# Four-layer graph network, first layer: the last four tiles' degrees from folded columns, the last chunk's products in feature halves

## What was changed

The first layer's order of work changes. The first twelve tiles (six pairs) go through chunks 0 to 2 only in the loop. Their six products with the last chunk follow behind it, each cut into two feature halves: first all six with feature half 0, then all six with half 1. The last four tiles' degrees no longer come from natural tiles: VectorE adds up the eight pairs of the last chunk of adjT (`fold`), TensorE sums the result over the partitions (`degrees`), and VectorE reads it back. Natural tiles 12 to 15 are not loaded, and natural tile 11 is summed on ScalarE instead of VectorE. The two pairs of the last chunk that belong to the last four tiles are loaded ahead of the other ending pairs. The products of those last four tiles end the layer, chunk by chunk. There are six buffers for high parts instead of four, two of them in T0, and the natural-row loads of the second layer wait for all products of the first.

```diff
-PAIRS0 = 4
+PAIRS0 = 6
...
-        pairs0 = [(m, c) for m in range(NP - 2) for c in range(NC)]
-        pairs0 += [(NP - 2, 0), (NP - 2, 1), (NP - 1, 0), (NP - 1, 1)]
-        pairs0 += [(m, c) for c in range(2, NC) for m in (NP - 2, NP - 1)]
+        LASTC = NC - 1
+        pairs0 = [(m, c) for m in range(NP - 2) for c in range(LASTC)]
+        HALVED = len(pairs0)
+        pairs0 += [(m, LASTC) for m in range(NP - 2)]
+        ENDING = len(pairs0)
+        pairs0 += [(m, c) for c in range(NC) for m in (NP - 2, NP - 1)]
+        loads0 = list(range(ENDING)) + [len(pairs0) - 2, len(pairs0) - 1] + list(range(ENDING, len(pairs0) - 2))
+        load_index = {n: i for i, n in enumerate(loads0)}
+        folded = list(range(HALVED, ENDING)) + [len(pairs0) - 2, len(pairs0) - 1]
+        TT = ring[:, 0:2, :]
...
# SyncE, loads
+            for m in range(1, NP - 2):
+                load_pair(3 * m)
+                load_pair(3 * m + 1)
+                if m < NP - 3:
+                    load_natural(2 * m + 2)
+                load_pair(3 * m + 2)
+                if m < NP - 3:
+                    load_natural(2 * m + 3)
+                    load_x(m + 1)
...
+                if m >= NP - 4:
+                    load_pair(HALVED + 2 * (m - NP + 4))
+                    load_pair(HALVED + 2 * (m - NP + 4) + 1)
+            for n in range(HALVED + 4, ENDING):
+                load_pair(n)
+            load_pair(len(pairs0) - 2)
+            load_pair(len(pairs0) - 1)
             load_x(NP - 2)
             load_x(NP - 1)
...
# ScalarE
-            for m in range(1, NP - 2):
+            for m in range(1, NP - 3):
                 scale_pair(m)
-                high(4 * m)
-                high(4 * m + 1)
-                high(4 * m + 2)
+                high(3 * m)
+                high(3 * m + 1)
                 sum_natural(2 * m + 2)
-                high(4 * m + 3)
...
+                high(3 * m + 2)
+                if m == NP - 4:
+                    sum_natural(2 * m + 3)
+            scale_pair(NP - 3)
+            for n in range(3 * (NP - 3), ENDING + 2):
+                high(n)
             scale_pair(NP - 2)
...
# TensorE
+            def half_product(n, k):
+
+                m, c = pairs0[n]
+                pe.wait_ge(low0, n + 1)
+                fc = slice(k * P, k * P + P)
+                for r in range(2):
+                    jt = 2 * m + r
+                    pe.wait_ge(features0, jt + 1)
+                    for i, (u, w) in enumerate(((UH, mh(n)), (UH, ML0[:, slot(n), :, :]), (UL, mh(n)))):
+                        last = pe.matmul(PS[:, 2 * c + k, :], u[:, jt, fc], w[:, r, :],
+                                         start=(jt == 0 and i == 0), stop=(jt == NT - 1 and i == 2))
+                return last
...
+            def degrees():
+
+                pe.wait_ge(deg_summed, 1)
+                for j in range(TC):
+                    last = pe.matmul(PS[:, 7, j:j + 1], TT[:, 0, j * P:j * P + P], ones[:, 0:1],
+                                     start=True, stop=True)
+                last.then_inc(deg_out, 1)
...
-            product(1)
-            product(2)
+            for n in range(1, HALVED):
+                product(n)
+            for n in range(HALVED, ENDING - 1):
+                half_product(n, 0)
             pe.wait_ge(gw_made, 1)
-            for n in range(3, last_pair[1] + 2):
+            degrees()
+            half_product(ENDING - 1, 0)
+            pe.wait_ge(deg_read, NP - 1)
+            for n in range(HALVED, ENDING):
+                half_product(n, 1).then_inc(done0, 1)
+            for n in range(ENDING, last_pair[1] + 1):
                 product(n)
             pe.wait_ge(w0_split, 1)
             rows(0)
+            product(last_pair[2] - 1)
             product(last_pair[2])
             rows(1)
...
# VectorE
+            def fold(i):
+
+                n = folded[i]
+                v.wait_ge(pair_loaded[slot(n)], 16 * pair_turn(n) + 16)
+                if i == 1:
+                    steps(v.tensor_tensor(TT, A[:, slot(folded[0]), :, :], A[:, slot(n), :, :], ALU.add))
+                if i > 1:
+                    steps.wait()
+                    steps(v.tensor_tensor(TT, TT, A[:, slot(n), :, :], ALU.add))
+
+            def fold_halves():
+
+                steps.wait()
+                v.tensor_tensor(TT[:, 0, :], TT[:, 0, :], TT[:, 1, :], ALU.add).then_inc(deg_summed, 1)
+
+            def folded_degrees():
+
+                t = slice(NT - TC, NT)
+                v.wait_ge(deg_out, 1)
+                steps(v.tensor_copy(deg[:, t], PS[:, 7, 0:TC]))
+                v.tensor_scalar(dis[:, t], PS[:, 7, 0:TC], EPS_DEG, None, ALU.add).then_inc(deg_read, 1)
...
-            for m in range(1, NP - 2):
+            for m in range(1, NP - 3):
                 split_pair(m)
-                low(4 * m)
-                low(4 * m + 1)
-                low(4 * m + 2)
-                sum_natural(2 * m + 3)
+                low(3 * m)
+                low(3 * m + 1)
+                if m < NP - 4:
+                    sum_natural(2 * m + 3)
+                else:
+                    fold(0)
+                    fold(1)
+                low(3 * m + 2)
                 natural_pair(m + 1)
-                low(4 * m + 3)
...
+            split_pair(NP - 3)
+            for n in range(3 * (NP - 3), HALVED):
+                low(n)
+            fold(2)
+            fold(3)
+            low(HALVED)
+            low(HALVED + 1)
+            fold(4)
+            low(HALVED + 2)
+            fold(5)
+            low(HALVED + 3)
+            fold(6)
+            fold(7)
+            fold_halves()
+            low(HALVED + 4)
+            low(HALVED + 5)
+            folded_degrees()
+            low(ENDING)
             split_pair(NP - 2)
...
# SyncE, second layer's loads
+            sp.wait_ge(done0, len(pairs0))
```

## What the kernel has to compute

```python
def _L0_gnn_ref(x, adj, W, b):                  # x: 2048 x 256, adj: 2048 x 2048, float32
    deg = adj.sum(axis=1)
    dis = (deg + 1e-8) ** (-0.5)
    h = (dis[:, None] * adj * dis[None, :]) @ x
    return h @ W.T + b
...
x = _layernorm(x + _L0_gnn_ref(x, adj, L0_gnn_W, L0_gnn_b), axis=-1)
x = _layernorm(x + _L1_gnn_ref(x, adj, ...), axis=-1)   # attention, then layers 2 and 3
...
```

## Baseline

| what | value |
|---|---|
| median of 3 runs | 665.77 us (665.72 to 666.42) |
| the profiled execution: its own time | 665.51 us |
| the profiled execution: span | 663.2 us |
| TensorE matmul busy (PE) | 630.4 us, 95% of the span |
| VectorE busy (DVE) | 560.9 us, 85% |
| ScalarE busy (ACT) | 396.7 us, 60% |
| loaded from memory | 88.74 MB over the whole span |
| one low part, VectorE, 128x1024 (L527) | 1252 ns mean, 32 of them |
| one high part, ScalarE, 128x1024 (L368) | 1052 ns mean, 32 of them |

### Profiler output for the unedited kernel

One profiled execution on the slowest core, in us unless ns is written; L12 is line 12 of the kernel. 1 busy time (PEld: TensorE's weight loads), 2 busy tenths in 40 slices (PEclk: granted clock), 3 DMA queues, 4 the chain that ended last, 5 costly groups with the idle time before them and its releaser, 6 DMA issues.

```text
span 663.2 us, 9874 instructions
## 1 busy us (share of the span) xinstructions
PE 630.4 (95%) x3648; PEld 547.9 (83%) x3648; DVE 560.9 (85%) x991; ACT 396.7 (60%) x636; POOL 133.0 (20%) x147
## 2 busy tenths in 40 slices
PE   1999989999999999999998999999999999999996
PEld 1887768888899999999986778888888878888896
DVE  4677679788888999999989999889989987967666
ACT  4565464554555656565789989688688436434320
POOL 0031340253034333444246000000100110100001
PEclk9999979999999999999999999999999999999999
DMA  8999991000313123223242332212212253283501
GB/s 328 400 400 398 404 377 77 1 2 1 128 64 125 68 76 117 86 106 127 65 134 67 116 107 95 96 65 95 96 62 66 66 213 126 88 292 132 187 1 63
DMA packets 39118, 91.46 MB, mean 138 GB/s; under 512 B 3616, under 2 KB 10400, under 8 KB 34976
## 3 DMA queue, kind: packets, MB, share of 16 engines
q1 hardware_dynamic: 39072, 90.85, 38.4%
HBM read 88.74 MB, written 2.10 MB: 137 GB/s over the span
## 4 chain that ended last, share of the span: by engine, by line
PE 64%; DVE 17%; issue 11%; POOL 4%; ACT 2%; DMA 1%; SPq 0%; POOLq 0%; DVEq 0%; ACTq 0%
PE PS L162 21%; PE PS L812 10%; PE PS L1577 9%; PE PS L176 7%; PE PS L781 7%; PE PS L799 3%; PE PS L1591 3%; POOL X L345 2%; DVE WL L994 1%; PE PS L785 1%; DMA A<-adjT 1%; DVE Zacc L1745 1%; DVE EL L1683 1%; DVE EM L1675 1%; DVE ring L983 1%
## 5 line engine op out<-in xcount | busy, mean ns | idle before, releaser
L162 PE MATMUL PS<-MH,UH 128*128 128x512 f32 x256 | 104.5, 408 | 19.8 <-DVE UL L520 13.3
L162 PE MATMUL PS<-MH,UL 128*128 128x512 f32 x256 | 102.3, 400 | 0.0
L162 PE MATMUL PS<-ML,UH 128*128 128x512 f32 x256 | 102.1, 399 | 0.0
L162 PEld LDWEIGHTS PS<-MH,UH 128*128 128x128 f32 x256 | 49.3, 192 | 34.2 <-issue 14.2
L883 ACT ACTIVATE WH<-PS 128x512 fp32r<-128x512 f32 x64 | 37.7, 595 | 64.5 <-PE PS L799 64.4
L203 POOL TENSOR_TENSOR rstd<-rstd,mhalf 128x4 f32<-128x4 f32 (+1 forms) x9 | 12.5, 1386 | 285.6 <-DVE rstd L198 285.6
L1339 ACT ACTIVATE MH<-ring 128x1024 fp32r<-128x1024 f32 x32 | 33.8, 1059 | 51.1 <-PE PS L1577 34.3
L955 POOL TENSOR_TENSOR row_dots<-X,GW 128x256 f32<-128x256 f32 x64 | 52.7, 853 | 55.7 <-DVE X L1028 41.4
L162 PEld LDWEIGHTS PS<-MH,UL 128*128 128x128 f32 x256 | 49.2, 192 | 11.8
L162 PEld LDWEIGHTS PS<-ML,UH 128*128 128x128 f32 x256 | 49.4, 193 | 10.6
L812 PE MATMUL PS<-UH,WH 128*128 128x256 f32 x192 | 56.0, 292 | 0.3 <-DVE WL L994 0.3
(11 more groups left out here) (208 smaller groups left out, 1843.7 us busy)
## 6 DMA issues: line engine op xcount, KB each, us to landing
natural<-adj SPq DMA_DIRECT2D x16, 1024.0 KB, 14.0
A<-adjT SPq DMA_DIRECT2D x32, 512.0 KB, 13.3
ring<-adj SPq DMA_DIRECT2D x16, 1024.0 KB, 4.8
ring<-adjT SPq DMA_DIRECT2D x32, 512.0 KB, 3.6
ring<-adjT SPq DMA_DIRECT2D x16, 1024.0 KB, 5.6
X<-x SPq DMA_DIRECT2D x8, 256.0 KB, 14.0
out<-X SPq DMA_DIRECT2D x3, 512.0 KB, 3.5
out<-X SPq DMA_DIRECT2D x2, 256.0 KB, 2.2
```

What stands on the lines that cost most here:

```text
L162: last = pe.matmul(PS[:, bank + k, :], u[:, jt, fc], m, start=(jt == 0 and n == 0), stop=(jt == NT - 1 and n == 2))
```

## A guess before measuring

Loads bound the kernel where the change acts, with DMA full at about 400 GB/s. Product 15 near 71 plus 52.5 us gave 123.3, with 3 us for folds 126.5, against 119.4 before: 673.0 us, range 666.5 to 679.0.

## Timing with the edit

The edit cost 1.2% of the run time.

The changed kernel takes 673.71 us (median; 673.3 to 673.95) against 665.75 us before (665.65 to 666.42): a ratio of 1.012, 95% interval 1.0108 to 1.0133. The span of the profiled execution went from 663.2 to 671.4 us, and all of the difference lies in the first layer: the second row product ended at 113.9 us before and ends at 122.15 us now, 8.3 us later, and what stands behind it moved along. Products are numbered from 0 in the order of the changed kernel: 15 to 17 are the pass of tiles 10 and 11, 18 to 23 the six deferred ones, 24 to 31 those of the last four tiles.

A forecast was written before the change was run, and what follows sets the result against it.

The forecast's parts named there:

- The loop is paced by the loads, and three products a pass do not cover them.: First layer's loop: a pass loads 3.75 MB, 9.8 us, against three products, 8.2 us, so TensorE starves early.
- The degrees of tiles 10 and 11 come at about 66.8: VectorE in the first layer: loads alone would give 63.3, but the first fold stands ahead and waits for later-queued pairs.
- product 15 starts near 71: First layer, TensorE: root, scaling, split and one low part take some 4 us after the degrees of tiles 10 and 11.
- 17 products and two row products behind that, 52.5 us: First layer, behind product 15's start: products at 2.75 us and row products at 2.89 us, reaching 123.3.
- 3 us for folds between the low parts: First layer's half products: remaining folds, 1.25 us each, delay low parts wanted every 1.4 us; layer ends at 126.5.
- The layers behind move along: Stages behind the first layer: they shift with its end, 7 us later, giving 673 us.
- The counter-case: First layer: folds delay nothing, features come 3 us sooner, layer ends 116.5, 663 us; faster by over 0.2% given 0.18.

## Looking back

### Why the prediction was right

The main cause of the 8 us is the deferral. The change takes 4 MB of loads away, but the degrees of tiles 10 and 11, the last that rest on natural rows, come only 2.6 us sooner (roots at 65.97 for 68.56), and five products more, 13.7 us of TensorE, stand behind them, because the six products with the last chunk were moved to behind the loop. With those six put back into the loop, whole, and the folds kept, the kernel took 663.55 us, 10.2 less than the change. In the deferred order the folds (VectorE's sums over the last chunk) cost as well: with all seven left out it took 666.72 us, 7.0 less than the change and still no less than before. No run took both away, so the two gains are not to be added up.

The account from the start of the pass over tiles 10 and 11 closes:

| | before | after | difference |
|---|---|---|---|
| TensorE starts the pass of tiles 10 and 11 | 73.17 | 70.95 | -2.2 |
| products behind it, at 2.75 us, and two row products at 2.89 | 12: 38.8 | 17: 52.5 | +13.7 |
| gaps, lower clock and the matmuls over the partitions (the rest) | 7.4 | 4.2 | -3.2 |
| the layer's last product ends | 119.3 | 127.6 | +8.3 |

Point by point.

*The loop is paced by the loads, and three products a pass do not cover them.* Right. The prediction set 9.8 us of loads against 8.2 us of products; the roots of successive passes came 10.4 us apart (43.32, 53.72), and TensorE's gaps up to product 15, the first that needs tiles 10 and 11, came to 9.5 us. With half of the bytes of eight natural tiles left out they fell to 2.5 us.

*The degrees of tiles 10 and 11 come at about 66.8, since the first fold stands ahead of them in VectorE's order; root, scaling, split and one low part take 4 us more, and product 15 starts near 71.* The fold's place and its price are right (3.5 us said, 3.7 measured, from ScalarE's last sum at 62.05 to 65.73), but the good fit of the start, 70.95, is luck: two misses cancel. The root started at 65.97, 0.8 us sooner than said, and the steps from it to product 15 took 5.0 us, 1.0 more than said, as the split and the low part ran beside additions on GpSimd (1.92 and 1.75 us, where they take 0.88 and 1.22 without). Without any folds these degrees come at 62.05 and with the first two folds put behind them at 62.58, for 65.73 in the change.

*17 products and two row products behind that, 52.5 us, and 3 us for folds between the low parts: the layer ends at 126.5.* Nearly right: 127.6 measured. (The terms as written, 123.3 and 3, make 126.3.) The fifth of the half products, which take one feature half each, started at 87.91 where 70.95, three products and four halves of 1.37 us give 84.7, so VectorE's row of folds and low parts cost 3.2 us there. The sum left out the matmuls over the partitions, 0.79 us, which is most of what was missing. TensorE's lower clock (0.91 from 60 to 80 us), which the sum did not hold either, cost nothing here: TensorE still waited 1.40 us for VectorE behind it.

*The layers behind move along.* Right: 8.3 us in the layer, 8.2 us in the span. The new wait ahead of the second layer's natural loads does not show: TensorE's waits between 120 and 185 us are 2.0 and 1.0 us in total, for 2.1 and 1.0 before.

*The counter-case: the folds delay nothing, TensorE works without a gap from 64, and the time is 663 us.* Without the folds TensorE did work without a gap, but from 67.31, and the kernel took 666.72 us. The 3 us by which the features were to come sooner than reckoned did not come.

What the prediction did not see is how close together two limits lie. One is TensorE's: without the folds it takes 53.3 us from the start of product 15 to the layer's last product, and with them 56.7. The other is VectorE's: from the degrees of tiles 10 and 11 to the low part of the fifth half product it takes 22.2 us with the folds, both in the changed kernel and with half of the bytes of eight natural tiles. Taking off either the folds (666.72 us) or those bytes (667.02 us) gives back about 7 us, and neither more. With the first two folds moved behind these degrees, the fastest of four executions (671.82 us) gained 3.1 us at product 15 and kept 1.8, but the median of the four is 674.66 us, so no gain is shown.

Putting the last chunk's products whole into the loop again, with the folds kept, gave 663.55 us: 0.43% under the time before (interval 0.29% to 0.56%). So the deferral costs some 10 us, and all the rest of the change together is worth about 2. Undone with it in that run were the halves and the places of the loads and folds that go with the deferral; what the halves alone cost is not shown. That run also left two things out: the matmuls over the partitions add into a bank with partial sums, and the last four tiles use the degrees of four other tiles; a kernel that keeps the products in the loop would still need a place for those sums, and none was tried.

### What to carry to other kernels

When transfers are taken away, look at what still waits for the last transfer that stays, and count the work behind it: fewer bytes help by the time that this last arrival moves, and work deferred past it can cost its full length (here five products, 13.7 us). Compare bytes and work pass by pass: the loop here, balanced at 4.25 MB and 11 us, is starved at 3.75 MB and 8.2 us, although both numbers fell. An operation put into an in-order engine ahead of a step on the critical path makes that step wait for the operation's own inputs as well: here VectorE stood 4.68 us before the first fold, with the degrees of tiles 10 and 11 behind it.

### What the runs showed of the hardware

The granted clock after a gap is not the same from one execution to the next. In the changed kernel a gap of 1.79 us, which ended at 27.14, was followed by eight matmuls 0.42 to 0.43 us apart, where 0.23 is usual: the lower of the two levels, 1.2 for 2.4 GHz. Without the folds a gap of the same 1.79 us, which ended at 26.82, was followed by none. With half of the bytes of eight natural tiles a gap of 1.76 us was followed by such a stretch (0.91 from 20 to 40 us), and in the profiled execution with the first two folds moved back gaps of 2.23 and 2.67 us were not (1.00 in every window to 140 us). The four executions of that last kernel took 671.82 us at a mean clock of 0.999 and 674.5 to 675.1 at 0.991 to 0.993; so the lower clock goes with about 3 us of spread.

The Trainium skill's page "TensorE: Matmul & The Clock Gate", section "Wait — 56ns, not 53.3ns?", gives 426.7 and 215.7 ns from start to start of 512 columns at the two levels. The trace agrees with the first (0.43 us) and shows 228 ns for the second (24 matmuls in 5.47 us), 6% more.

In the changed kernel VectorE's low parts from 69.16 us on took 1.75 us and 3.43 us for two, instead of 1.22 us each, while GpSimd added the bias; a row of its timeline of GpSimd:

```profile
66.64 6.53 POOL L362 TENSOR_TENSOR X<-X,bias 128x256 f32<-128x256 f32 x6
```

The three low parts that ran wholly or partly beside it were 1.5 us longer together, on the row of VectorE that set the time. The Trainium skill's page "SBUF — State Buffer", section "SBUF: two separate sides", says that a VectorE operation with two SBUF inputs and a GpSimd operation that reads SBUF exclude each other for a whole instruction. The trace agrees that they hold each other up: two additions that began at 33.54 us, while VectorE waited, took 1.43 us, 0.72 each, and the six here 1.09 each. The 0.5 us by which a low part grew is less than one such addition.
